# Two streams of a transformer turn moved one stage apart in a single-core kernel

## What was changed

Of the eight qkv tiles only the first stream's four are done ahead of attention. The second stream's four run among attention units 0 to 7, which are the first stream's: q and v of a tile in one unit, k in the next (`QV_AT`, `K_AT`), with its squares, square roots and rotation there too. Units go by pair of windows first, then by pair of heads, so that the first four need two tiles only. Hidden tiles 0 to 2 of the first stream's feed-forward run in steps 19 to 21 of the attention loop (`W1_AT`), among the last o products of the second stream. The second matmul of the first stream is cut in two, and its later half stands behind the second stream's first matmul. The last hidden tile holds 42 value and 42 gate columns; both now go through one matmul group of 106 columns and not two of 42. Buffers change to allow this: squares, rotation scratch and gelu outputs get a buffer of their own (`side`), the next input is loaded into `YN`, hidden tiles 2 to 5 lie in V, and the transposed shares have two buffers, not three.

```diff
+FULL = (MH - 1) * P
+WIDE = P // 2 + TAIL
...
-    ATTN_UNITS = [(p, g, s) for s in two for p in range(PAIRS_H) for g in range(NT // 2)]
-
-
-    TURN_AT = {1: len(TILE_UNITS) - 2, 2: len(TILE_UNITS) - 1}
-    WO_AT, LATE_AT, NORM_AT, NT_AT, HIGH_AT, LOW_AT, RSTD_AT = 14, 15, 17, 18, 19, 20, 14
-
-
-    HIDDEN_PARTS = (0,), (1,), (2, 3), (4, 5)
+    ATTN_UNITS = [(p, g, s) for s in two for g in range(NT // 2) for p in range(PAIRS_H)]
+
+
+    M8, AHEAD = len(TILE_UNITS), NT
+    TURN_AT = {1: AHEAD - 2, 2: AHEAD - 1, 3: 4, 5: 5, 7: 6, 9: 7}
+    QV_AT, K_AT = {0: 4, 2: 5, 4: 6, 6: 7}, {1: 4, 3: 5, 5: 6, 7: 7}
+    WO_AT, LATE_AT, NORM_AT, NT_AT, LOW_AT, RSTD_AT = 14, 15, 16, 17, 18, 13
+    W1_AT = {19: 0, 20: 1, 21: 2}
+
+
     U = len(ATTN_UNITS)
-    TLAG, DLAG, PLAG, VLAG, OLAG, RB, TR, TB = 2, 1, 3, 5, 6, 4, 3, 2
...
-        Wqkv, Wo, W1, W2 = (weight(n, shape) for n, shape in (("wqkv", [KD, 3 * INNER]), ("wo", [PAIRS_H, D]), ("w1", [KD, 2 * HID]), ("w2", [MH, D])))
+        Wqkv, Wo, W1, W2 = (weight(n, shape) for n, shape in (("wqkv", [KD, 3 * INNER]), ("wo", [PAIRS_H, D]), ("w1", [KD, 2 * FULL + WIDE]), ("w2", [MH, D])))
...
-        O = [R.sb(f"o{s}", [NT, INNER]) for s in two]
+        YN = [R.sb(f"y_next{s}", [NT, D]) for s in two]
+        side = R.sb("side", [3, 2 * LH * LD])
...
-        SQ, T2 = ([flat3(x).rearrange("p (h d) -> p h d", d=LD) for x in part] for part in (SM[0:TB], SM[TB:2 * TB]))
-        GL = [flat3(SM[i // 2])[:, i % 2 * S:(i % 2 + 1) * S] for i in range(RB)]
+        SQ = side[:, 0].rearrange("p (h d) -> p h d", d=LD)
+        T2 = [side[:, 1 + i].rearrange("p (h d) -> p h d", d=LD) for i in range(TB)]
+        GL = [side[:, 1 + i // 2, i % 2 * S:(i % 2 + 1) * S] for i in range(RB)]
...
-        AFF = lambda s, k: SPARE[2 + k][:, 0:S] if s else flat3(SM[3])[:, k * S:(k + 1) * S]
+        VR = [R.rounded(f"v{s}", [NT, LH, LD]) for s in two]
+        AFF = lambda k: side[:, 0, k * S:(k + 1) * S]
...
-            return (SPARER if low else SPARE)[2 * s + (m - 2) // 2][:, m % 2 * S:(m % 2 + 1) * S]
+            return (VR if low else V)[s][:, m - 2].rearrange("p h d -> p (h d)")
...
+        hidden_groups = lambda s, ms: [((n, s, m), w) for m in ms for n, w in (("g", "S"), ("a", "V")) if m < MH - 1 or n == "a"]
+        w2_group = lambda s, g: [(("w2", s, g), "V")]
+        for m in range(AHEAD):
             groups += [(("q", m), "V"), (("k", m), "V"), (("v", m), "S")]
             if m >= TLAG:
                 groups += [(("qkT", m - TLAG, c), "S") for c in range(2)]
-        for k in range(U + VLAG):
+        for k in range(U + OLAG):
             if k < U:
                 groups += [(("sim", k, b), "V") for b in range(2)]
             if k in TURN_AT:
                 groups += [(("qkT", TURN_AT[k], c), "S") for c in range(2)]
+            if VLAG <= k < U + VLAG:
+                groups += [(("o", k - VLAG), "heads")]
             if PLAG <= k < U + PLAG:
                 groups += [(("pT", k - PLAG, 0), "S"), (("pT", k - PLAG, 1), "V")]
-            if k >= VLAG:
-                groups += [(("o", k - VLAG), "heads")]
+            if k in QV_AT:
+                groups += [(("q", QV_AT[k]), "V"), (("v", QV_AT[k]), "S")]
+            if k in K_AT:
+                groups += [(("k", K_AT[k]), "V")]
...
+        groups += hidden_groups(0, (3,)) + wo_groups(1) + hidden_groups(0, (4,)) + [(("late", 1), "late")] + hidden_groups(0, (5,))
+        groups += nT_groups(1) + w2_group(0, 0) + hidden_groups(1, range(MH)) + w2_group(0, 1)
...
+                        def add_bias(s):
+
+                            pool.wait_ge(*ring.moved(t, ("late", s)))
+                            nc.gpsimd.tensor_tensor(Y[s][:], Y[s][:], b2[:].unsqueeze(1).broadcast_to([P, NT, D]), ALU.add).then_inc(*yb2.up())
...
+                        for u in range(U):
+                            divide(u)
+                            if u in K_AT:
+                                rope(K_AT[u])
                             if u == RSTD_AT:
                                 rstd_of(0)
-                        for s in two:
-                            pool.wait_ge(*ring.moved(t, ("wo", s, NT // 2 - 1)))
-                            nc.gpsimd.tensor_tensor(O[s][:, :, D:2 * D], Y[s][:], b2[:].unsqueeze(1).broadcast_to([P, NT, D]), ALU.add).then_inc(*yb2.up())
+                        add_bias(0)
                         rstd_of(1)
+                        add_bias(1)
...
+                        def sum_squares(m):
+
+                            v.wait_ge(*sq.at(t, 2 * m + 2))
+                            nc.vector.tensor_reduce(ss[m % TB][:], SQ, AX, ALU.add).then_inc(*ssum.up())
...
+                            if k - 1 in K_AT:
+                                invert(K_AT[k - 1])
+                                scale_queries(K_AT[k - 1])
+                            if k in QV_AT:
+                                v.wait_ge(*ring.ready(t, ("qkT", QV_AT[k] - TB, 1)))
+                                rotate(QV_AT[k], 0)
+                            if k in K_AT:
+                                sum_squares(K_AT[k])
+                                rotate(K_AT[k], 1)
...
+                        def gelu(n):
+
+                            s, m = n // MH, n % MH
+                            r = P if m < MH - 1 else TAIL
+                            name = ("g" if m < MH - 1 else "a", s, m)
+                            gate = gate_rows(m)
+                            act.wait_ge(*ring.ready(t, name))
+                            if n >= RB:
+                                act.wait_ge(*ring.moved(t, ("a", (n - RB) // MH, (n - RB) % MH)))
+                            nc.scalar.activation(GL[n % RB][0:r, :], ring.bank(name)[gate, :], ACT.Gelu, bias=bg[gate, m:m + 1])\
+                                .then_inc(*(ring.out(name) if m < MH - 1 else tail_gelu.up()))
...
+                            if k in QV_AT:
+                                squares(QV_AT[k], 0)
+                                values(QV_AT[k])
+                            if k in K_AT:
+                                squares(K_AT[k], 1)
+                                roots(K_AT[k])
...
-                                for name, at in (("g", HID), ("a", 0)):
+                                r = P if m < MH - 1 else WIDE
+                                for name, at in (("g", FULL), ("a", 0)) if m < MH - 1 else (("a", FULL),):
                                     bank = ring.take(pe, t, (name, s, m))
...
-                                if pair == 0 and g == 0:
-                                    pe.wait_ge(*ring.moved(t, ("qkT", (s + 1) * NT - 1, 1)))
+                                if pair == 0:
+                                    pe.wait_ge(*ring.moved(t, ("qkT", s * NT + 2 * g + 1, 1)))
...
+                            if k in QV_AT:
+                                times_wqkv(QV_AT[k], "q")
+                                times_wqkv(QV_AT[k], "v")
+                            if k in K_AT:
+                                times_wqkv(K_AT[k], "k")
...
+                            if k in W1_AT:
+                                pe.wait_ge(*w_split.at(l, 3))
+                                times_w1(0, (W1_AT[k],))
+                        times_w1(0, (3,))
                         times_wo(1)
-                        times_w1(0, HIDDEN_PARTS[1])
+                        times_w1(0, (4,))
                         shift_late(1)
-                        times_w1(0, HIDDEN_PARTS[2] + HIDDEN_PARTS[3])
+                        times_w1(0, (5,))
                         turn_normed(1)
                         pe.wait_ge(*w2_split.at(l, 4))
-                        times_w2(0)
+                        times_w2(0, 0)
                         times_w1(1, range(MH))
+                        times_w2(0, 1)
                         turn_y(t, False)
-                        times_w2(1)
+                        times_w2(1, 0)
+                        times_w2(1, 1)
                         ring.close_pe()
 
```

More of the change, by code:

```diff
@@ L1448, in _ @@
                         sp.dma_start(tile[:, 0:MH - 1], b1[0:(MH - 1) * P].rearrange("(m p) -> p m", p=P), allow_slow_non_contiguous=True).then_inc(win["small"], 16)
[L1449 removed]
+                        sp.dma_start(tile[gate_rows(MH - 1) if half else slice(0, TAIL), MH - 1:MH], b1[(MH - 1) * P:HID].rearrange("(p m) -> p m", m=1), allow_slow_non_contiguous=True).then_inc(win["small"], 16)
                     sp.wait_ge(*ring.used(t0, ("w2", STREAMS - 1, NT // 2 - 1)))
@@ L1505, in _, with rope @@
                         t = l * PAIRS + p
-                        for m in range(M8):
+                        def rope(m):
                             i = m % TB
@@ L1696, in _ @@
                                 low_nT(0)
[L1698 to L1711, removed]
-                            if n % MH:
-                                hidden_low(n - 1)
@@ L1765, in _ @@
                     for name, W in weights:
```

(68 more changed lines are left out.)

200 lines of the change are left out of this document (88 added, 112 removed).

## What the kernel has to compute

```python
def _layer(x, wqkv, qs, ksc, wo, lg, lb, w1, b1, w2, b2):
    h = shift_token(x)              # second half of the features from the token before
    q, k, v = split(h @ wqkv, 3)    # in 8 heads of 64
    q = l2norm(q) * qs
    k = l2norm(k) * ksc
    q, k = rotary_xpos(q, k)
    o = local_attention(q, k, v)    # each window of 128 sees itself and the one before
    x = x + o @ wo
    h = shift_token(x)
    h = layernorm(h) * lg + lb
    a, g = split(h @ w1 + b1, 2)    # 682 value and 682 gate columns
    h = a * gelu(g, approximate=False)
    return x + h @ w2 + b2
for l in range(2):
    x = _layer(x, wqkv[l], q_scale[l], k_scale[l], wo[l], ln_g[l], ln_b[l], w1[l], b1[l], w2[l], b2[l])
```

## Baseline

| what | value |
|---|---|
| median of three runs | 2278.57 us (2275.17 to 2282.2) |
| profiled execution's own time | 2277.21 us |
| its span | 2275.5 us |
| TensorE (PE) busy | 1768.2 us, 78% |
| VectorE (DVE) busy | 1415.7 us, 62% |
| ScalarE (ACT) busy | 847.9 us, 37% |
| GpSimd (POOL) busy | 767.4 us, 34% |
| mean granted TensorE clock | 0.874 of full speed |

### One profiled run, no edit

One profiled execution on the slowest core, in us unless ns is written; L12 is line 12 of the kernel. 1 busy time (PEld: TensorE's weight loads), 2 busy tenths in 40 slices (PEclk: granted clock), 3 DMA queues, 4 the chain that ended last, 5 costly groups with the idle time before them and its releaser, 6 DMA issues.

```text
span 2275.5 us, 37002 instructions
## 1 busy us (share of the span) xinstructions
PE 1768.2 (78%) x10760; PEld 1406.3 (62%) x10760; DVE 1415.7 (62%) x4185; ACT 847.9 (37%) x2211; POOL 767.4 (34%) x671
## 2 busy tenths in 40 slices
PE   7587754116647588998899898888899989889888
PEld 6565654115425466776676676666677667667666
DVE  2368876773116687567558548547756755854864
ACT  2232211001201157247247337425724723732742
POOL 1023221302742275035126216305503512620630
PEclk8588775556878799999999999998999999999999
DMA  6264413102544410010010010040001001001001
GB/s 222 89 192 138 140 53 114 38 0 77 110 79 163 156 44 20 19 39 20 20 39 20 20 39 20 11 132 3 20 19 39 20 20 39 20 16 42 20 11 47
DMA packets 127204, 132.32 MB, mean 58 GB/s; under 512 B 33069, under 2 KB 117761, under 8 KB 125985
## 3 DMA queue, kind: packets, MB, share of 16 engines
q1 hardware_dynamic: 84768, 79.35, 11.5%
q10 hardware_dynamic: 36096, 42.08, 5.3%
q0 software_dynamic: 6144, 8.52, 2.3%
HBM read 82.51 MB, written 47.42 MB: 57 GB/s over the span
## 4 chain that ended last, share of the span: by engine, by line
PE 47%; DVE 9%; issue 5%; ACT 4%; POOL 0%; ACTq 0%; DVEq 0%; POOLq 0%
PE layer_bank L124 12%; PE layer_bank L125 10%; PE layer_bank L126 10%; PE layer_bank L1994 4%; PE layer_bank L1981 4%; PE layer_bank L1967 4%; ACT layer_scores L1819 2%; PE layer_bank L1890 2%; DVE layer_o L1645 1%; PE layer_bank L1908 1%; DVE layer_ss L1607 1%; DVE layer_along_t L1574 1%; DVE layer_scores L1575 1%; DVE layer_scores L1576 1%; PE layer_bank L1918 1%
## 5 line engine op out<-in xcount | busy, mean ns | idle before, releaser
L1509 POOL TENSOR_TENSOR layer_along_t<-layer_along_t,layer_scores 128x1024 f32<-128x1024 f32 x64 | 174.1, 2720 | 377.6 <-DVE layer_scores L1576 372.4
L1819 ACT ACTIVATE layer_scores<-layer_scores,layer_nmax 128x256 f32<-128x256 f32 (+1 forms) x512 | 239.9, 474 | 64.6 <-DVE layer_nmax L1672 64.6
L1672 DVE CUSTOM_DVE_ANT_0 layer_scores<-layer_bank,layer_mask 128x256 f32<-128x256 f32 (+1 forms) x512 | 169.8, 387 | 50.3 <-PE layer_bank L1967 44.9
L124 PE MATMUL layer_bank<-layer_wqkv_high,layer_hT 128*128 128x512 f32 x384 | 158.8, 413 | 33.1 <-DVE layer_wqkv_low_r L1561 24.4
L1981 PE MATMUL layer_bank<-keep_ident,layer_scores 128*128 128x128 f32 x896 | 134.4, 291 | 52.7 <-DVE layer_o L1646 24.4
L1846 ACT ACTIVATE layer_scores<-layer_bank,layer_b_g 128x512 f32<-128x512 f32 x96 | 66.0, 688 | 286.0 <-PE layer_bank L126 286.0
L124 PE MATMUL layer_bank<-layer_hT,layer_w_high 128*128 128x512 f32 (+1 forms) x384 | 153.1, 399 | 15.8 <-DVE layer_oT L1660 15.8
L1981 PEld LDWEIGHTS layer_bank<-keep_ident,layer_scores 128*128 128x128 f32 x896 | 100.4, 146 | 96.3 <-issue 35.0
L126 PE MATMUL layer_bank<-layer_wqkv_high,layer_oT 128*128 128x512 f32 x384 | 154.2, 402 | 0.0
L125 PE MATMUL layer_bank<-layer_wqkv_low_r,layer_hT 128*128 128x512 f32 x384 | 153.7, 400 | 0.0
L125 PE MATMUL layer_bank<-layer_oT,layer_w_high 128*128 128x512 f32 (+1 forms) x384 | 152.3, 397 | 0.0
(11 more groups left out here) (300 smaller groups left out, 4537.7 us busy)
## 6 DMA issues: line engine op xcount, KB each, us to landing
layer_y<-y SPq DMA_DIRECT2D x18, 512.0 KB, 4.0
mlstm_m<-running_max SPq DMA_DIRECT2D x8, 1024.0 KB, 9.4
layer_along_t<-x SPq DMA_DIRECT2D x16, 512.0 KB, 4.4
y<-layer_o ACTq DMA_DIRECT2D x16, 512.0 KB, 4.3
out<-layer_along_t ACTq DMA_DIRECT2D x16, 512.0 KB, 5.3
expert_rows<-router_row ACTq DMA_DIRECT2D x8, 528.0 KB, 4.6
nrm_ctx<-ctx SPq DMA_DIRECT2D x8, 512.0 KB, 7.1
nrm_x<-x SPq DMA_DIRECT2D x8, 512.0 KB, 7.8
```

The lines of the kernel that those rows point to most:

```text
L124: nc.tensor.matmul(out, wh, dh, start=start, stop=False)
L1509: nc.gpsimd.tensor_tensor(T1[i][:], T1[i][:], T2[i], ALU.add).then_inc(*roped.up())
L1672: ins = nc.vector.tensor_tensor_reduce(SM[k % RB][:, c, own, :], psum[:, own, :], mask[:, own, :], -1.0, 3.0e38, ALU.add, ALU.min, nmax[k ...
L1819: ins = nc.scalar.activation(x, x, ACT.Exp, bias=nmax[k % RB][:, c:c + 1], scale=-1.0, accum_out=den[k % RB][:, c:c + 1])
```

## Measured

| kernel | median us | runs |
|---|---|---|
| before | 2278.07 | 4 (2275.17 to 2282.2) |
| after | 2572.56 | 4 (2569.14 to 2579.62) |

What follows compares the result with a forecast made beforehand. TensorE was taken to set the pace, busy 166.21 of 182.00 us a turn. Terms: -2.8 - 8.2 - 1 + 6 = -6 us a turn, -48 us over eight turns, giving 2231 us, range 2175 to 2290.

Steps and rivals of the forecast that it cites:

- the second stream's qkv as filler: Switch from qkv to attention: the fill costs 8.2 us a turn; the second stream's qkv wins back up to 8.2 us.
- 6 us net: ScalarE among attention's exponentials: table loads of 10.2 us a turn plus root waits, 16 us; 10 hidden behind TensorE, 6 charged.
- The strongest way to the other side: Mixed stage: ScalarE bounds it; every root waits 3.36 us, loss of 14.6 us exceeds 12 us gained, about 2299 us; slower 0.13.
- The idle time at the end of attention: Hole of 8.2 us in the first stream's norm chain: with the second matmul's later half, only 1 us a turn gained.
- The 42 gate columns beside the 42 value columns: Last hidden tile: 12 wide matmuls a turn fewer, at 0.23 us apiece, saving 2.8 us a turn.

## Looking back

### Why the prediction was wrong

The forecast was 2231 us (2175 to 2290), faster by 6 us a turn; measured were 2572.56 us, slower by 36.8 us a turn.

**Main cause.** Running the second stream's qkv among the first stream's attention units costs 196 of the 294 us: with all qkv put back ahead of attention, and everything else as changed, the kernel took 2376.5 us. In the mixed stage (units 0 to 7, among which those tiles now run) no engine is full, TensorE being busy 45.4 of 64.6 us; they wait for each other. Each tile's norm and rotation goes from TensorE to ScalarE, VectorE, GpSimd, VectorE and back to TensorE, and at each engine it stands in one queue with the attention units. In one case GpSimd adds the rotation (2.3 us) only behind its division of a unit's shares; VectorE stands 3.85 us for that before it scales the queries, with the next unit's masks behind; ScalarE stands 4.43 us for those masks, and TensorE 6.10 us for the queries that it has to transpose, which it then does at a granted clock of 0.50 (1.97 us, where the same eight took 0.89 in the kernel before). That such waits cost the time is shown for 108 of the 196 us: with the scaling and the transposes one unit later in their queues, the same work took 2464.2 us (108 us less), and with the add ahead of the division 2493.1 us (79 us less).

**The step that failed.** The prediction took the second stream's qkv as filler for the first 19.3 us of attention, in which it counted 11.1 us of TensorE's work, and so worth up to 8.2 us a turn. It priced the mixing by ScalarE alone, at 6 us net for table loads and for its wait for VectorE's sums. What VectorE, GpSimd and TensorE would wait for it put at nothing, without a reason. Filler for an idle engine must hang on nothing that is late; this one brought a chain over four engines of its own, and two rotation buffers to carry it. Measured, qkv and units 0 to 14 take 119 us a turn mixed and 93.5 us apart: 25.5 us lost where 2.2 (8.2 less 6) were to be won. Of these 25.5, TensorE was idle 14.0 us longer, and busy 11.5 us longer with about as many matmuls, at a lower granted clock (0.84 in the mixed stage).

Nor was that start of attention as empty as the 8.2 us say. In the kernel before (window, its length; busy us of TensorE, of its weight loads, of VectorE, ScalarE, GpSimd; granted clock, then DMA):

```profile
1207.88:1227.16 19.28, 15.49 (x93) 10.67 (x93) 16.07 (x69) 15.25 (x53) 12.84 (x11) 0.73 0.18 55
```

TensorE was idle 3.8 us of it; it was busy 15.49 us, which at a granted clock of 0.73 is 11.3 us of work at full speed, much as counted. So the other 4.4 us were its lower clock. VectorE had 3.2 us left, while four more tiles bring it some 16 us of work, as an estimate (half of the 31.9 us that it was busy while eight were done ahead of attention).

**The rival it named.** The strongest way to the other side was to be ScalarE, by table loads and by waits for VectorE's sums. It was the wrong engine: with the eight added table loads a turn taken out the kernel took 2576.3 us, no less, and ScalarE's waits for VectorE grew by the 82 us of the loads. Its waits for those sums were 5.5 us in the whole changed kernel, where they had been 109.7. The Trainium skill, "ScalarE: Activation LUTs", section "Table sets: the hidden batching unit", advises to batch calls by table set; here the loads lay in idle time. They lasted 1.28 us, as the section "What ACT_TABLE_LOAD costs" of the same page of the Trainium skill says. The drain of about 1.38 us that this section adds for every switch is not to be seen: a load that begins at 1286.69 us is followed by its square root at 1287.98.

**What it did not see.** The prediction put two more parts of the change at nothing. With both put back, and all qkv ahead of attention again, the kernel took 2299.0 us, 78 us less than with qkv alone put back. In the traces this is: one buffer of squares where there were two, so that their sum stands ahead of the rotation (a tile of qkv ahead of attention takes 6.0 us, not 5.1); and three hidden tiles moved out of the place where they covered the second stream's layer norm, so that TensorE now waits 4.97 us there in each turn. The diff showed both; what each costs by itself was not run.

**What held.** The idle time at the end of attention was to shrink by 1 us: from the first wo to the first W1 matmul it takes 27.9 us, and took 29.1. The 42 gate columns beside the 42 value columns were to save 1.4 us a stream: the second stream's first feed-forward matmuls take 15.65 us and took 16.85, so 1.2 us.

**Open.** Of the 196 us of the move, 88 stay with the later scaling and turning, and putting the add first as well gives nothing more (2469.3 us). On top of the later scaling and turning, squares taken ahead of the exponentials gave 9 us (2455.1 us), and table loads left out in that order another 14 (2441.1 us), from one run each and hardly more than the 10 us by which runs of the changed kernel differ. A second cause within the 196 us was not tested by itself: VectorE's scaling of the queries, slowed beside GpSimd (last section), by 0.88 us for each of four tiles, is 3.5 us a turn or 28 us in all at most. That the rest comes from eight banks and two rotation buffers, which keep every engine within about one unit of the others, is a guess; more buffers were not tried. The last 21 us over the kernel before (2299.0 against 2278.3) were not taken apart by runs; in the turn read, units 0 to 14 take 47.0 us where they took 44.5, which for eight turns makes 20 of them, and why they do is open.

### What to carry to other kernels

Before one stage is laid among another to fill its idle time, follow one item of it through all engines and write down, at each queue, what stands ahead of it and what stands behind it: busy shares say whether there is room, not whether a wait at the head of a queue holds up the other stage. Where a producer is late, take its consumer from the queue a step later, which alone gave back 108 us here. And when work is moved to fill one hole, look what it covered where it stood.

### What the runs showed of the hardware that was not expected

VectorE's scaling of the queries, a product of two operands in SBUF (128x512), took 680 to 689 ns in all 64 cases of the kernel before, and after the change 680 to 1560 ns, in two groups: 680 to 689 in 32 cases, 1555 to 1560 in the 32 of the mixed tiles. The line of before, and below it that of after (count: shortest, median, longest ns):

```profile
L1592 DVE TENSOR_TENSOR layer_along_t<-layer_along_t,layer_rn x64: 680/683/689, 816.9 to 2137.6; 128x512 f32<-128x512 f32 x64
```

```profile
L1622 DVE TENSOR_TENSOR layer_along_t<-layer_along_t,layer_rn x64: 680/1122/1560, 826.9 to 2451.5; 128x512 f32<-128x512 f32 x64
```

Each of the 32 slow ones began 0.03 us behind a GpSimd product that scales the keys and lasts 1.04 us; one, at 1294.58 us, ends 0.56 us after GpSimd's does. So two engines that were to work side by side took turns. Here the one that started second lost: in 56 of the 64 cases of before, VectorE's scaling began 0.16 us ahead of GpSimd's addition of the rotation and kept its 0.68 us, and the addition took 2.73 to 2.79 us, where it took 2.40 to 2.41 in the other eight and 2.34 in a case of the changed kernel in which VectorE stood idle. One such pair of before, and below it one of after:

```profile
816.88 0.68 DVE L1592 TENSOR_TENSOR layer_along_t<-layer_along_t,layer_rn 128x512 f32<-128x512 f32 x1
817.05 2.76 POOL L1509 TENSOR_TENSOR layer_along_t<-layer_along_t,layer_scores 128x1024 f32<-128x1024 f32 x1
```

```profile
1294.54 1.04 POOL L1527 TENSOR_TENSOR layer_along_t<-layer_along_t,layer_rn 128x512 f32<-128x512 f32 x1
1294.58 1.56 DVE L1622 TENSOR_TENSOR layer_along_t<-layer_along_t,layer_rn 128x512 f32<-128x512 f32 x1 [3.85 <-POOL layer_along_t L1522]
```

The Trainium skill, "SBUF — State Buffer", section "Who interferes with whom", says that a VectorE instruction with two SBUF inputs contends with a GpSimd instruction that reads SBUF; the trace agrees, by the 0.88 us that this last scaling took longer than the 0.68 of before.
